# The first K projection of a fused adaLN block on eight cores, accumulated chunk by chunk as its modulation arrives

### What does this kernel compute?

```python
mod = (silu(c) @ wmod).reshape(8, 6, 1, 1024)
sa, ca, ga, sb, cb, gb = ...
h = layernorm(x) * (1 + ca) + sa            # x: 2048 tokens x 1024 on each core
q, k = relu(h @ Wq.T) / 8, relu(h @ Wk.T) / 8
v, u = h @ Wv.T, silu(h @ Wu.T)             # 16 heads of 64
kv = k^T v                                  # per head, over all 2048 tokens
x = x + ga' * ((srms_norm(q kv) * u) @ Wo.T)
h = layernorm(x) * (1 + cb) + sb
x = x + gb' * int8_linear(h, weight, bias)  # per-token and per-channel scales
```

### What was edited?

The first tile's K opens six PSUM banks at once (4, 5, 6, 0, 1, 7) and runs chunk by chunk over six of the eight units; the other two follow as before. Wk comes as eight loads of one chunk each, two of them before each of x groups 4 to 7, with no wait for `wa`, and groups 5, 6 and 7 get buffers of their own. c is loaded as one row, spread over the partitions by a matmul with ones, and its silu reads PSUM. In `xhat` the addition of epsilon, the power -0.5 and the negated mean are made on GpSimd in place of VectorE and ScalarE, for all sixteen groups. `xhat` of a group now stands before `wa_sum` in program order, the scaling of chunks 0 to 2 stands behind the transposes, and groups 4 to 7 are normalised ahead of the first K. VectorE takes half of the second tile's scalings.

```diff
+    xe = {g: sb(f"xe{g}", [128, D], at=h1_at + 16384 + 4096 * (g - 5)) for g in (5, 6, 7)}
+    c_row = sb("c_row", [1, D], at=tmp_at)
...
+    def x_prev(g):
+        return g - 2 * XR if g - XR in xe else g - XR
...
+    def load_wk(dc):
+        w_tok["wk", dc] = POOL.dma(sl_k8[dc], wk[:, :, dc],
+                                   bass.AP(d_w["wk"], dc * 512, [[2 * NC * 512, 128], [NC * 512, 2], [1, 512]]))
...
-    t_cr = SP.dma(sl_r, silr[:], bass.AP(d_cr, 0, [[0, 128], [1, D]]))
+    t_cr = SP.dma(sl_r, c_row[:], d_cr.ap())
...
-    t_silr = ACT.do(lambda e: e.activation(out=silr[:], in_=silr[:], func=AF.Silu), t_cr)
+    for hf in range(2):
+        t = PE.do(lambda e, hf=hf: e.matmul(pb[4 + hf][:], on_f[0:1, :], c_row[:, 512 * hf:512 * hf + 512],
+                                            start=True, stop=True), t_cr, t_ones)
+        t_silr = ACT.do(lambda e, hf=hf: e.activation(out=silr[:, 512 * hf:512 * hf + 512], in_=pb[4 + hf][:],
+                                                      func=AF.Silu), t)
...
-    load_w("wk", wk, 0, wa_tok[4])
-    load_w("wk", wk, 1)
+    for g in range(4, 8):
+        for dc in (2 * g - 8, 2 * g - 7):
+            load_wk(dc)
+        load_x(POOL, g, g, ())
...
-        t = DVE.do(lambda e: e.bn_aggr(out=mv[j][:], in_=bn6[j][:]), t)
-        t = DVE.do(lambda e: e.tensor_scalar_add(out=rt[j][:], in0=mv[j][:, 1:2], scalar1=1e-5),
-                   t, xh_tok.get(g - 4))
-        t = DVE.do(lambda e: e.reciprocal(out=rt[j][:], in_=rt[j][:]), t)
-        t = ACT.do(lambda e: e.activation(out=rt[j][:], in_=rt[j][:], func=AF.Sqrt), t)
-        t = DVE.do(lambda e: e.scalar_tensor_tensor(out=nmr[j][:], in0=mv[j][:, 0:1], scalar=-1.0,
-                                                    in1=rt[j][:], op0=ALU.mult, op1=ALU.mult), t)
+        t = DVE.do(lambda e: e.bn_aggr(out=mv[j][:], in_=bn6[j][:]), t, nm_tok.get(g - 4))
+        t = POOL.do(lambda e: e.tensor_scalar(out=rt[j][:], in0=mv[j][:, 1:2], scalar1=1e-5, scalar2=None,
+                                              op0=ALU.add), t, xh_tok.get(g - 4))
+        t = POOL.do(lambda e: e.tensor_tensor(out=rt[j][:], in0=rt[j][:], in1=mhalf, op=ALU.pow), t, t_mh)
+        t = nm_tok[g] = POOL.do(lambda e: e.tensor_scalar(
+            out=nmr[j][:], in0=mv[j][:, 0:1], scalar1=rt[j][:, 0:1], scalar2=-1.0,
+            op0=ALU.mult, op1=ALU.mult), t)
...
+            if i == 1 and c % 2:
+                ev_tok[i, dc] = DVE.do(lambda e, d=d, dc=dc: e.tensor_scalar(
+                    out=h1[:, i, dc], in0=bank[:, 512 * d:512 * d + 512], scalar1=ca1[:, dc:dc + 1],
+                    scalar2=sa_c[:, dc:dc + 1], op0=ALU.mult, op1=ALU.add), tp, t_mod_a[0])
+                continue
...
+    def k_first(units):
+        units = list(zip((4, 5, 6, 0, 1, 7), units))
+        last = {}
+        for dc in range(NC):
+            for b, (hf, j) in units:
+                last[b] = PE.do(lambda e, b=b, hf=hf, j=j, dc=dc: e.matmul(
+                    pb[b][:], h1[:, 0, dc, 128 * j:128 * j + 128], wk[:, hf, dc],
+                    start=(dc == 0), stop=(dc == NC - 1)),
+                    ev_tok[0, dc], w_tok["wk", dc], t_silr, inc=(dc == NC - 1))
+        for b, (hf, j) in units:
+            k_tok[0, j] = k_free[b] = ACT.do(lambda e, b=b, hf=hf, j=j: e.activation(
+                out=kT[j][:, 512 * hf:512 * hf + 512], in_=pb[b][:], func=AF.Relu, scale=0.125), last[b])
...
     for dc in range(4):
+        xhat(dc)
         wa_sum(dc)
-        xhat(dc)
     for c in range(4):
         transp(0, c)
+    for dc in range(3):
+        scale(dc)
     for dc in range(4, NC):
         wa_sum(dc)
+        scale(dc - 1)
         if dc == 5:
-            for d in range(5):
-                scale(d)
-        if dc > 5:
-            scale(dc - 1)
+            xhat(4)
     scale(NC - 1)
-    for g in range(4, 9):
-        load_x(POOL, g, g, (x_free.get(g - XR),))
+    for g in range(5, 8):
+        xhat(g)
+    load_x(POOL, 8, 8, (x_free[x_prev(8)],))
     load_w("wv", wv, 0)
...
-    for n, (hf, j) in enumerate(eight):
+    k_first(eight[:6])
+    for hf, j in eight[6:]:
         kproj(0, hf, j)
-        if n >= 4:
-            xhat(n)
```

More of the change, by code:

```diff
@@ L194, in build_nc @@
     sl_a = [Slot(nc, f"a{j}") for j in range(NC)]
-    sl_w = {(w, hf): Slot(nc, f"{w}{hf}") for w in ("wk", "wv", "wq", "wu") for hf in range(2)}
+    sl_w = {(w, hf): Slot(nc, f"{w}{hf}") for w in ("wv", "wq", "wu") for hf in range(2)}
+    sl_e = {g: Slot(nc, f"xe{g}") for g in (5, 6, 7)}
+    sl_k8 = [Slot(nc, f"wk{dc}") for dc in range(NC)]
     sl_c = Slot(nc, "const")
@@ L203, in build_nc, with xbuf @@
     x_free = {}
+    def xbuf(g):
+        return xe[g] if g in xe else xr[g % XR]
+    def x_prev(g):
+        return g - 2 * XR if g - XR in xe else g - XR
     def load_x(q, key, g, after):
         s = key % XR
+        if key in xe:
+            x_tok[key] = q.dma(sl_e[key], xe[key][:], bass.AP(d_x, g * 128 * D, [[D, 128], [1, D]]), *after)
+            return
         x_tok[key] = q.dma(sl_x[q][s], xr[s][:],
@@ L258, in build_nc @@
     t_mod_a = [None]
+    nm_tok = {}
     def xhat(g):
         i, j = divmod(g, 4)
-        x = xr[g % XR]
+        x = xbuf(g)
         for hf in range(2):
@@ L266, in xhat @@
                 out=bn6[j][:, 6 * hf:6 * hf + 6], in_=x[:, 512 * hf:512 * hf + 512]), x_tok[g])
-        t = DVE.do(lambda e: e.bn_aggr(out=mv[j][:], in_=bn6[j][:]), t)
-        t = DVE.do(lambda e: e.tensor_scalar_add(out=rt[j][:], in0=mv[j][:, 1:2], scalar1=1e-5),
-                   t, xh_tok.get(g - 4))
-        t = DVE.do(lambda e: e.reciprocal(out=rt[j][:], in_=rt[j][:]), t)
-        t = ACT.do(lambda e: e.activation(out=rt[j][:], in_=rt[j][:], func=AF.Sqrt), t)
-        t = DVE.do(lambda e: e.scalar_tensor_tensor(out=nmr[j][:], in0=mv[j][:, 0:1], scalar=-1.0,
-                                                    in1=rt[j][:], op0=ALU.mult, op1=ALU.mult), t)
+        t = DVE.do(lambda e: e.bn_aggr(out=mv[j][:], in_=bn6[j][:]), t, nm_tok.get(g - 4))
[5 more added lines that the diff above has]
+            op0=ALU.mult, op1=ALU.mult), t)
         xh_tok[g] = x_free[g] = ACT.do(lambda e: e.activation(
             out=xh[j][:], in_=x[:], func=AF.Identity, scale=rt[j][:, 0:1], bias=nmr[j][:, 0:1]),
-            t, tp_tok.get((i - 1, 3)))
+            t, tp_tok.get((i - 1, 3)), t_silr if g < 2 else None)
     def transp(i, c):
@@ L317, in mm8 @@
         return t
+    b7 = [None]
     k_tok, v_tok, kv_tok = {}, {}, {}
@@ L327, in kproj @@
         t = kp_tok[i] = mm8(lambda dc: h1[:, i, dc, 128 * j:128 * j + 128], lambda dc: wk[:, hf, dc],
-                            b, free, w_tok["wk", hf], each=lambda dc: ev_tok[i, dc])
+                            b, free, w_tok["wk", NC - 1], each=lambda dc: ev_tok[i, dc])
         k_tok[i, j] = ring["free"][b] = ACT.do(lambda e: e.activation(
@@ L331, in kproj @@
             t, kv_tok.get((0 if i == 2 else i - 1, j)) if i != 1 else None)
+    k_free = {}
+    def k_first(units):
[10 more added lines that the diff above has]
+                out=kT[j][:, 512 * hf:512 * hf + 512], in_=pb[b][:], func=AF.Relu, scale=0.125), last[b])
+        for b in ring["banks"]:
+            ring["free"][b] = k_free[b]
+        b7[0] = k_free[7]
     def vproj(i, hf, j):
@@ L346, in kvprod @@
                 stop=(i == NT - 1 and j == 3 and p % 4 == 3)),
-                k_tok[i, j], v_tok[i, j], inc=(p == NC - 1))
+                k_tok[i, j], v_tok[i, j], k_free[0], k_free[1], inc=(p == NC - 1))
         kv_tok[i, j] = t
-    b7 = [None]
     row_tok = {}
@@ L497, in more_x @@
     def more_x(g, *weights):
-        load_x(POOL, g, g, (x_free[g - XR],))
+        load_x(POOL, g, g, (x_free[x_prev(g)],))
         for w, dst, hf in weights:
```

### What did one profiled run look like?

How to read it: one execution, slowest core, us unless ns; L and a number is a source line. 1 busy time by engine, 2 the same in 40 slices (tenths; PEclk the granted TensorE clock), 3 DMA queues, 4 the chain that set the end, 5 groups by cost and what they waited for, 6 DMA issues and landing times.

```text
span 515.1 us, 6444 instructions; the slowest of 8 cores (510.0 to 515.1 us)
## 1 busy us (share of the span) xinstructions
PE 407.8 (79%) x2068; PEld 189.2 (37%) x2068; DVE 297.0 (58%) x521; ACT 237.2 (46%) x348; POOL 58.9 (11%) x92
## 2 busy tenths in 40 slices
PE   0004669968988998886996989999999999998852
PEld 0002224424534543432542334444444443443321
DVE  0388550184867827547874646567465575667831
ACT  1134165443457223167645574376743766433420
POOL 1021011010000000000001201121111220111311
PEclk9999996989999999999897999999999999998987
DMA  7999969999947757901049933634646345464685
GB/s 203 338 323 192 254 189 235 212 195 265 330 172 228 244 183 220 333 20 49 35 168 257 286 106 61 125 71 114 123 83 120 73 95 123 81 123 82 106 139 81
DMA packets 17984, 85.45 MB, mean 166 GB/s; under 512 B 2336, under 2 KB 2336, under 8 KB 12832
## 3 DMA queue, kind: packets, MB, share of 16 engines
q0 software_dynamic: 8064, 33.56, 34.4%
q1 hardware_dynamic: 9888, 51.49, 31.8%
HBM read 68.26 MB, written 25.17 MB: 181 GB/s over the span
## 4 chain that ended last, share of the span: by engine, by line
PE 52%; DVE 18%; ACT 12%; issue 10%; DMA 4%; POOL 1%; DVEq 1%; SPq 0%; ACTq 0%; POOLq 0%
PE pb L314 44%; DVE junk L453 4%; DMA wa<-wmod_a 3%; DVE bn L265 3%; ACT rn L618 2%; PE pb L616 2%; PE pb L379 2%; ACT osq L608 2%; DVE h L704 2%; DVE am L707 1%; DMA stage<-wmod_b 1%; PE pb L342 1%; DVE wm_c L423 1%; PE pb L284 1%; PE pb L606 1%
## 5 line engine op out<-in xcount | busy, mean ns | idle before, releaser
L314 PE MATMUL pb<-fq,xqT 128*128 128x512 bf16 x256 | 62.7, 394 | 10.2 <-ACT xqT L730 9.7
L314 PE MATMUL pb<-wk_s,h 128*128 128x512 bf16 x256 | 63.0, 406 | 8.4 <-DVE h L462 5.8
L314 PE MATMUL pb<-h,wu_s 128*128 128x512 bf16 x256 | 61.8, 385 | 0.0
L314 PE MATMUL pb<-h,wq_s 128*128 128x512 bf16 x256 | 61.4, 384 | 0.0
L314 PE MATMUL pb<-wv_s,h 128*128 128x512 bf16 x256 | 60.2, 386 | 0.0
L314 PE MATMUL pb<-wo_s,u_s 128*128 128x512 bf16 x256 | 58.3, 379 | 0.9 <-DVE u_s L598 0.9
L284 PE MATMUL pb<-id_b,xh 128*128 128x128 bf16 x128 | 13.3, 260 | 49.7 <-ACT xh L274 48.2
L623 DVE SCALAR_TENSOR_TENSOR q_s<-rn,pb 128x512 bf16<-128x512 f32 x32 | 22.0, 687 | 43.7 <-ACT rn L621 40.5
L370 DVE SCALAR_TENSOR_TENSOR accb<-stage,silc,accb 128x1024 f32<-128x1024 f32 x28 | 36.0, 1284 | 10.7 <-DMA stage<-wmod_b 8.3
L314 PEld LDWEIGHTS pb<-wk_s,h 128*128 128x128 bf16 x256 | 25.9, 102 | 43.2 <-issue 18.6
L314 PEld LDWEIGHTS pb<-fq,xqT 128*128 128x128 bf16 x256 | 25.3, 101 | 44.0 <-issue 17.7
(11 more groups left out here) (90 smaller groups left out, 539.5 us busy)
## 6 DMA issues: line engine op xcount, KB each, us to landing
stage<-wmod_b SPq DMA_DIRECT2D x16, 1024.0 KB, 7.4
xr<-x_tm POOLq DMA_DIRECT2D x16, 512.0 KB, 16.3
wa<-wmod_a SPq DMA_DIRECT2D x8, 1024.0 KB, 23.3
xr<-x_tm SPq DMA_DIRECT2D x16, 512.0 KB, 3.3
out_tm<-row_gbb SPq DMA_DIRECT2D x4, 2048.0 KB, 21.9
out_tm<-xr POOLq DMA_DIRECT2D x16, 512.0 KB, 8.3
out_tm<-h POOLq DMA_DIRECT2D x16, 512.0 KB, 5.5
stage<-wo SPq DMA_DIRECT2D x4, 1024.0 KB, 14.2
```

The source lines that it names most:

```text
L314: t = PE.do(lambda e, dc=dc: e.matmul(pb[bank][:], lhs(dc), rhs(dc), start=(dc == 0), stop=(dc == NC - 1)), *after, each(dc) if each else ...
```

### What were the times without the change?

| | before |
|---|---|
| time, median of 3 runs | 517.1 us |
| the profiled execution: time | 517.22 us |
| its span on the slowest core | 515.1 us |
| PE busy | 407.8 us (79%) |
| DVE busy | 297.0 us (58%) |
| ACT busy | 237.2 us (46%) |
| POOL busy | 58.9 us (11%) |
| chain that ended last | PE 52%, DVE 18%, ACT 12%, issue 10%, DMA 4% |

### Faster or slower?

The kernel now needs 3.0% more time.

The change makes the kernel slower: 532.55 us (median of 4 runs, 531.94 to 533.58) against 517.15 us (4 runs), a ratio of 1.0304 with a 95% interval of 1.028 to 1.0328. One of the four runs before fell in a second, slower state (537.83 us), in which the cores of a die show a lower granted clock; every ratio here compares runs outside that state.

What follows compares the result with a forecast made beforehand. The prediction took the first tile's K as serial behind VectorE, its last chunk then set by DMA. From 517.1 us it took 8 early and 3 in later tiles, and gave back 1 for Wv: 507.0 us, range 501 to 513.

Steps and rivals of the forecast that it cites:

- The early part: First tile's K, serial behind VectorE: the change removes this, so the second tile's K starts near 74 us, some 8 us saved.
- The last modulation piece: Early loads: with Wk and x 4 to 7 competing from the start, it lands at 53 to 55 us, from near 49.
- the 57 to 58 forecast: First tile's last scaled chunk: ready at 57 to 58 us after two sums, scaling and fixed steps; no gain there.
- normalising groups 5 to 7, put at 8 us: After the first tile's last scaled chunk, ahead of evictions: these groups take another 8 us by estimate.
- Its small steps go to GpSimd: Normalisation: it no longer visits ScalarE for a root, its small steps running on GpSimd instead.
- a gain of 3 us in the later tiles: From group 8 onward: with the roots gone, 3 of TensorE's 4.5 us not busy are recovered.
- priced at 1 us: Wv's load queues on GpSimd behind group 7's steps, with DMA at 0.97 to 0.99: 1 us given back.
- The path to a slower kernel that was named, 519 us: Last modulation piece delayed to 65 us, late Wv starves the saturated stretch: 519 us; chance of slower 0.07.
- an early lead of 8 us: Saving at the second tile's K start, near 74 us instead of 81.8, subtracted in full from the kernel's time.

### Why was the prediction wrong?

Forecast was 507 us, in a range of 501 to 513, faster with a chance of 0.88; measured was 532.55.

- **The early part: right in direction, with one term too small.** The forecast had the second tile's K start near 74 us instead of 81.8, 8 us saved. It started at 76.8, and the first V 6.7 us early. The last modulation piece was not delayed (landing 41.0 us after issue, 40.5 before), and the first tile's last scaled chunk was ready at 53.9 us, ahead of the 57 to 58 forecast. But normalising groups 5 to 7, put at 8 us, took 14.0 us (53.9 to 67.9), because their x landed 48.4 to 52.2 us after its issue; Wk's last pieces, too, held their matmuls until 60.8 us. Of the competing loads x and Wk came late, the modulation did not.
- **The step that failed: "Its small steps go to GpSimd", counted as a gain of 3 us in the later tiles and, for the loads of x behind those steps, at no cost.** GpSimd also issues the loads of x and of the weights, in program order with those steps, and the steps wait for statistics that VectorE makes in its own program order, of a group that has landed. The loads of groups 13 to 15, out at 102 to 110 us before, went out at 135.6, 147.1 and 157.4 us, each behind the steps of the group before it, and the third tile's K took 35.0 us instead of 17.1. **That is the main cause of the measured loss of 15.4 us.** With these loads, and Wq between them, moved ahead of the steps and nothing else the kernel took 521.55 us, 11.0 us less; the kernel before, given only the steps of groups 12 to 15 on GpSimd, became slower by a factor of 1.041, some 21 us. The gain of 3 us did not come either: from the first V to the third tile's K took 45.9 us, 42.6 before.
- **The same coupling was seen for Wv and priced at 1 us.** Wv went out at 67.4 us behind group 7's steps (45.1 before), DMA stood at a share of 0.11 from 60 to 70 us, and TensorE waited 2.95 us for the first of the other modulation rows, whose load stands behind Wv: busy 5.60 of 10 us from 110 to 120 us, 7.40 before. Issuing Wv earlier, besides the loads of groups 13 to 15, gave 3.6 us; with Wq also moved behind those loads it gave 2.0 us, near the noise. The path to a slower kernel that was named, 519 us, joined a delayed modulation piece, which did not happen, to a late Wv starving a saturated stretch. Its second half was this mechanism, for the wrong loads, and the two together were priced at 2 us.
- **That an early lead of 8 us would last to the end was also wrong.** With the loads and Wv both early the third K started 10.7 us ahead and ended where it did before, because group 15, behind Wq in a saturated queue, landed at about 146 us. With Wq behind it the kernel took 512.0 us: in the best order that was run the change is worth 5.5 us and not 10. In that run VectorE waits for a piece of Wo in the third tile (7.0 us) and for no x load there.

That Wk in eight pieces made DMA's saturation worse was not run by itself, nor were c as one row or VectorE's half of the second tile's scalings. The pages of before and after show the same bytes on that queue in more packets and more time (34.4% of 515.1 us is 177 us, 34.9% of 531.4 us is 185 us):

```profile
q0 software_dynamic: 8064, 33.56, 34.4%
```

```profile
q0 software_dynamic: 9952, 33.56, 34.9%
```

The Trainium skill, Perfetto Trace Analysis, section DMA Optimizations, says that DMAs under 2 KB carry a significant overhead each; these rows agree, with 1,888 more packets and 8 us more (by the same pages, 2,336 packets of all queues were under 2 KB before and 4,465 after), but no run here takes the pieces away alone.

### What carries over to other kernels?

Before moving work to an engine because it is idle, read what else its queue issues: a step that waits for data holds back every load behind it, and a load that feeds the next such step closes a ring, here 10 to 12 us a turn. Put the issue of loads ahead of the steps in program order, and those needed first ahead of those needed last. And before counting an early gain to the end, find the next thing that ends last: here it was a load in a full DMA queue, and another order of the same bytes moved it, by 7.6 and 6.0 us with Wq issued behind the last x load.

### What did the runs show of the hardware that was not expected?

GpSimd's one-column steps have a short length, and longer ones beside some VectorE instructions. While VectorE rested, near 134 us, the addition, the power and the product took 0.22, 0.57 and 0.27 us; while VectorE multiplied Wo at 143.8 us, the first two took 0.97 and 1.34 us, and while it accumulated a modulation row at 163.7 us, the power and the product took 1.60 and 0.92 us. Timeline of the kernel after:

```profile
143.76 2.34 DVE L460 TENSOR_TENSOR wo_s<-stage,row_g 128x1024 bf16<-128x1024 f32 x2
144.07 0.97 POOL L295 TENSOR_SCALAR rt<-mv 128x1 f32<-128x1 f32 x1 [7.28 <-DVE mv L294]
145.19 1.34 POOL L297 TENSOR_TENSOR rt<-rt,cst 128x1 f32<-128x1 f32 x1
...
163.68 9.62 DVE L422 SCALAR_TENSOR_TENSOR accb<-stage,silc,accb 128x1024 f32<-128x1024 f32 x7
163.79 1.60 POOL L297 TENSOR_TENSOR rt<-rt,cst 128x1 f32<-128x1 f32 x1
165.57 0.92 POOL L298 TENSOR_SCALAR nmr<-mv,rt 128x1 f32<-128x1 f32 x1 [0.18 <-POOL rt L297]
```

The long ones shown run beside a VectorE instruction with two inputs in SBUF. The Trainium skill, SBUF — State Buffer, section Who interferes with whom, says that such a VectorE instruction contends with a GpSimd instruction that reads SBUF; the rows agree. Beside VectorE's statistics, with one input, the three steps kept their short times (0.22, 0.57 and 0.26 us at 96.9 us); the addition ahead of the last two rows took 0.49 us, mostly beside a one-input multiplication by VectorE. In the kernel after this cost at most 2 us a group in the third tile and 2.8 us for group 4. It was not the cause of the loss: the same steps are in the kernel that took 512.0 us.
